# Residual sums of the projection and of the down products: from VectorE to an identity product on TensorE and a copy on ScalarE

**Profile.** How to read it: one execution, slowest core, us unless ns; L and a number is a source line. 1 busy time by engine, 2 the same in 40 slices (tenths; PEclk the granted TensorE clock), 3 DMA queues, 4 the chain that set the end, 5 groups by cost and what they waited for, 6 DMA issues and landing times.

```text
span 175.9 us, 3388 instructions; the slowest of 8 cores (171.0 to 175.9 us)
## 1 busy us (share of the span) xinstructions
PE 140.9 (80%) x1226; PEld 95.8 (54%) x1226; DVE 128.5 (73%) x272; ACT 80.1 (46%) x154; POOL 61.4 (35%) x86
## 2 busy tenths in 40 slices
PE   5839999793599679989898899997998697885512
PEld 5727877471244246676766567787675553342300
DVE  2273758999898772794898887577869589666493
ACT  2112437314959876932353223424202278778300
POOL 8050342959899979910060030404010000001010
PEclk9985999999659999999999999999999999999965
DMA  4892379059000011120000000006002200000011
GB/s 83 224 260 75 78 182 250 17 77 300 2 4 3 5 47 48 30 63 0 0 0 0 0 2 4 0 0 89 4 0 49 48 2 6 2 2 0 6 60 60
DMA packets 14195, 9.14 MB, mean 52 GB/s; under 512 B 3745, under 2 KB 13729, under 8 KB 14178
## 3 DMA queue, kind: packets, MB, share of 16 engines
q1 hardware_dynamic: 10752, 6.36, 15.2%
q10 hardware_dynamic: 3426, 2.56, 5.8%
HBM read 5.18 MB, written 0.52 MB: 32 GB/s over the span
## 4 chain that ended last, share of the span: by engine, by line
PE 30%; issue 21%; DVE 17%; POOL 11%; ACT 9%; DMA 8%; SPq 2%; DVEq 0%; POOLq 0%; ACTq 0%
PE banks L269 7%; ACT probs L790 5%; DVE negmax L1178 5%; DMA q_stack<-m_T 4%; DMA xr<-in_x 4%; PE banks L464 4%; PE banks L235 3%; PE banks L254 3%; PE banks L291 2%; PE banks L245 2%; POOL wf L997 2%; POOL w_grid L1001 2%; POOL w_quantized L1010 2%; POOL wf L983 2%; PE banks L328 2%
## 5 line engine op out<-in xcount | busy, mean ns | idle before, releaser
L1178 DVE TENSOR_REDUCE negmax<-banks 128x2 f32<-128x512 f32 x64 | 40.5, 683 | 10.0 <-PE banks L291 10.0
L790 ACT ACTIVATE probs<-banks 128x512 f32<-128x512 f32 x64 | 34.1, 602 | 12.0 <-PE banks L309 11.9
L464 PE MATMUL banks<-ident 128*128 128x128 f16 x326 | 22.7, 227 | 2.1 <-POOL ident L1039 2.0
L464 PEld LDWEIGHTS banks<-ident 128*128 128x128 f16 x326 | 20.2, 102 | 5.3 <-issue 2.6
L269 PE MATMUL banks<-w_gu,f_qT 128*128 128x352 f32 x64 | 20.1, 462 | 0.7 <-ACT f_qT L698 0.7
L291 PE MATMUL banks<-k_stack,q_stack 48*128 48x256 f16 x128 | 13.0, 285 | 8.5 <-ACT probs L790 5.0
L328 PE MATMUL banks<-probs,v_aug 128*32 128x256 f32 x256 | 18.0, 400 | 2.0 <-ACT oT L823 1.0
L269 PEld LDWEIGHTS banks<-w_gu,f_qT 128*128 128x128 f32 x64 | 11.8, 190 | 6.8 <-ACT f_qT L698 1.2
L309 PE MATMUL banks<-q_stack,k_stack 50*128 50x256 f16 x128 | 12.4, 281 | 3.0 <-DMA q_stack<-m_T 1.9
L1022 POOL TENSOR_TENSOR hq<-h_grid,h_scale 128x704 f32<-128x704 f16 x4 | 5.6, 1408 | 25.6 <-DVE h_grid L76 25.6
L966 POOL TENSOR_TENSOR rstd_L<-var_eps_L,minus_half 128x2 f32<-128x2 f32 x2 | 1.4, 696 | 36.6 <-DVE var_eps_L L1099 36.6
(11 more groups left out here) (131 smaller groups left out, 243.2 us busy)
## 6 DMA issues: line engine op xcount, KB each, us to landing
k_stack<-k_parts SPq DMA_DIRECT2D x24, 64.0 KB, 2.6
q_stack<-q_parts SPq DMA_DIRECT2D x14, 64.0 KB, 3.8
nat_gate<-in_L_ffn_w_down SPq DMA_DIRECT2D x1, 704.0 KB, 5.6
nat_gate<-in_L_ffn_w_gate SPq DMA_DIRECT2D x1, 640.0 KB, 5.4
nat_up<-in_L_ffn_w_up ACTq DMA_DIRECT2D x1, 640.0 KB, 5.9
xr<-in_x SPq DMA_DIRECT2D x2, 256.0 KB, 6.7
out<-y SPq DMA_DIRECT2D x4, 128.0 KB, 1.8
w_kv<-in_L_xattn_kv_w ACTq DMA_DIRECT2D x2, 192.0 KB, 7.9
```

The costliest lines, as they stand in the source:

```text
L464: nc.tensor.matmul(dst[:, 0:P], ident16[:, :], ident16[:, :], start=True, stop=True)
L790: read(nc.scalar.activation(probs[:, h % 8, :], bank_of(name), ACT.Exp, scale=SCALE), name)
L1178: read(nc.vector.tensor_reduce(negmax[l][b][:, :, j, p], bank_of(name).rearrange("p (t k) -> p t k", t=T), AX_X, ALU.max, negate=True), name)
```

**Timings so far.**

| what | value |
|---|---|
| median of 3 runs | 178.5 us (176.53 to 178.59) |
| profiled execution, its own time | 177.74 us |
| its span on the slowest core | 175.9 us |
| PE busy | 140.9 us (80%) |
| DVE busy | 128.5 us (73%) |
| ACT busy | 80.1 us (46%) |
| POOL busy | 61.4 us (35%) |

**Task.**

```python
x = x + _L0_xattn_ref(_layernorm(x), ctx_768, q_w, q_b, kv_w, kv_b, proj_w, proj_b)  # ... out @ proj_w + proj_b
x = x + _L0_ffn_ref(_layernorm(x), w_gate, w_up, w_down)   # fp4 rounding of inputs, weights and hidden rows
x = x + _L1_xattn_ref(_layernorm(x), ctx_768, mask, Wq, Wkv)
x = x + _L1_ffn_ref(_layernorm(x), ternary_weight, bias, act_scale)
```

**Change tried.** The projection's accumulation is opened by a product of the identity with xr[b], and so is that of each down product, so that the bank holds the sum. ScalarE copies the bank back into xr: once for each projection, and once for each down product. In batch 0 the statistics and y are computed from the copied xr; in batch 1, for the down products, VectorE reads the bank for both, and ScalarE's copy waits until y is written. The six sums leave VectorE. The identity product of the projection's first tile and those of the down products stand ahead of the wait for the transposed operand.

```diff
--- before.py
+++ after.py
@@ -371,9 +371,19 @@
 
             def project(b):
 
+                name = f"PJ{b}"
                 pe.wait_ge(sem("loaded_pj"), 16)
-                wait_read(pe, f"OX{b}")
-                tokens(f"PJ{b}", yT[b], w_pj, (P, P), 0)
+                pe.wait_ge(sem(f"xb_ready{b}"), 1)
+                take_bank(pe, name)
+                for t in range(T):
+                    dst = bank_of(name)[:, t * C:(t + 1) * C]
+                    nc.tensor.matmul(dst, ident[:, :], xr[b][:, t, :], start=True, stop=False)
+                    if t == 0:
+                        wait_read(pe, f"OX{b}")
+                    for c in range(KC):
+                        last = nc.tensor.matmul(dst, yT[b][:, c, t * P:(t + 1) * P], w_pj[:, c, :],
+                                                start=False, stop=(c == KC - 1))
+                filled(last, name)
 
             def rows_t(name, src, t):
 
@@ -408,12 +418,16 @@
 
             def down(t, b):
                 name = f"DN{t}{b}"
+                wait_read(pe, f"PJ{b}")
+                take_bank(pe, name)
+                dst = bank_of(name)[:, 0:C]
+                nc.tensor.matmul(dst, ident[:, :], xr[b][:, t, :], start=True, stop=False)
                 for part in range(2):
                     wait_read(pe, f"H{t}{part}{b}")
-                take_bank(pe, name)
-                filled(product(bank_of(name)[:, 0:C],
-                               lambda c: hqT[:, c, t * P:(t + 1) * P],
-                               lambda c: w_dn[:, c, :], range(IC)), name)
+                for c in range(IC):
+                    last = nc.tensor.matmul(dst, hqT[:, c, t * P:(t + 1) * P], w_dn[:, c, :],
+                                            start=False, stop=(c == IC - 1))
+                filled(last, name)
 
             def query1(b):
                 pe.wait_ge(sem(f"Q_y{b}"), T)
@@ -833,6 +847,15 @@
                 nc.scalar.activation(mag[:, cols], xn[:, cols], ACT.Abs, scale=2.0 ** 22
                                      ).then_inc(sem("mag_ready"), 1)
 
+            def projected(b):
+                copy(f"PJ{b}", xr[b][:, :, :], bank_of(f"PJ{b}").rearrange("p (t c) -> p t c", t=T))
+
+            def downed(t, b):
+
+                if b > 0:
+                    act.wait_ge(sem(f"Q_y{b}"), t + 1)
+                copy(f"DN{t}{b}", xr[b][:, t, :], bank_of(f"DN{t}{b}")[:, 0:C])
+
             def silu_of(t, c, b):
                 name = f"G{t}{c}{b}"
                 if b > 0:
@@ -909,6 +932,8 @@
                 if k is not None:
                     weight_part(1, 0, k)
                 attend(0, n)
+                if n == 20:
+                    projected(0)
             bring_table(ACT.Silu)
             attend(0, 23)
             weight_part(1, 1, 0)
@@ -922,18 +947,21 @@
             transposed("OX1", 1)
             quantized(1, 0)
             magnitudes(slice(0, I))
+            projected(1)
             weight(2)
             silu_of(1, 0, 0)
             silu_of(1, 1, 0)
             hidden(0, 0)
             magnitudes(slice(0, T * C))
             quantized(0, 1)
+            downed(0, 0)
             quantized(1, 1)
             magnitudes(slice(0, I))
             for c in range(2):
                 silu_of(0, c, 1)
             hidden(1, 0)
             magnitudes(slice(0, I))
+            downed(1, 0)
             silu_of(1, 0, 1)
             hidden(0, 1)
             silu_of(1, 1, 1)
@@ -944,9 +972,11 @@
             query_fill(1)
             bring_table(ACT.Exp)
             hidden(1, 1)
+            downed(0, 1)
             late_query(0)
             late_query_hi(0)
             late_query_fill(0, (2,))
+            downed(1, 1)
             late_query(1)
             copy_max(1, 0, 0)
             late_query_hi(1)
@@ -1086,11 +1116,17 @@
             def need(n):
                 dve.wait_ge(sem("dve_chain"), n)
 
+            def rows(a):
+                return lambda t: a[:, t, :]
+
+            def downed(b):
+                return (lambda t: bank_of(f"DN{t}{b}")[:, 0:C]) if b > 0 else rows(xr[b])
+
             def deviation(s, src, b, ts=range(T)):
 
                 aggr = []
                 for t in ts:
-                    aggr.append(step(nc.vector.bn_stats(stats[s][b][:, t, :], src[:, t, :])))
+                    aggr.append(step(nc.vector.bn_stats(stats[s][b][:, t, :], src(t))))
                 for n, t in enumerate(ts):
                     need(aggr[n])
                     last = step(nc.vector.bn_aggr(mean_var[s][b][:, t, :], stats[s][b][:, t, :]))
@@ -1106,7 +1142,7 @@
                 need(step(nc.vector.tensor_tensor(rstd_f[s][b][:, cols], rstd[s][b][:, cols], factor, ALU.mult)))
 
             def scaled(s, src, b, t, r):
-                return nc.vector.tensor_scalar(y[b][:, t, :], src[:, t, :], mean_var[s][b][:, t, 0:1],
+                return nc.vector.tensor_scalar(y[b][:, t, :], src(t), mean_var[s][b][:, t, 0:1],
                                                r[:, t:t + 1], ALU.subtract, ALU.mult)
 
             def normalize(s, src, b, meanwhile=lambda: None):
@@ -1207,22 +1243,19 @@
                          name)
                     if l == 1:
                         wait_read(dve, name)
+                        wait_read(dve, f"DN{t}{b}")
                         nc.vector.tensor_tensor(xr[b][:, t, :], xr[b][:, t, :], o_n[b][:, t, :], ALU.add
                                                 ).then_inc(sem(f"x3_ready{b}"), 1)
 
             def add_projection(b):
                 name = f"PJ{b}"
-                dve.wait_ge(sem(f"xb_ready{b}"), 1)
-                wait_filled(dve, name)
-                read(nc.vector.tensor_tensor(xr[b][:, :, :], xr[b][:, :, :],
-                                             bank_of(name).rearrange("p (t c) -> p t c", t=T), ALU.add), name)
                 wait_read(dve, name)
-                deviation("F", xr[b], b)
+                deviation("F", rows(xr[b]), b)
 
             def normalize_input(b):
                 dve.wait_ge(sem(f"F_rstd{b}"), 1)
                 for t in range(T):
-                    scaled("F", xr[b], b, t, rstd["F"][b]).then_inc(sem(f"F_y{b}"), 1)
+                    scaled("F", rows(xr[b]), b, t, rstd["F"][b]).then_inc(sem(f"F_y{b}"), 1)
 
             def scale_down(src, n, scales, cols):
                 fp4_scaled(nc.vector, step, need, src, n, scales, xn[:, cols]).then_inc(sem("xn_ready"), 1)
@@ -1278,32 +1311,30 @@
                 meanwhile()
                 round_off(h_grid[t][:, :], slice(0, I)).then_inc(sem(f"h_grid_ready{b}"), 1)
 
-            def add_down(t, b):
-                name = f"DN{t}{b}"
-                wait_filled(dve, name)
-                read(nc.vector.tensor_tensor(xr[b][:, t, :], bank_of(name)[:, 0:C], xr[b][:, t, :], ALU.add), name)
-
             def spread1(b, ts=range(T)):
 
                 for t in ts:
-                    wait_read(dve, f"DN{t}{b}")
-                deviation("Q", xr[b], b, ts)
+                    if b > 0:
+                        wait_filled(dve, f"DN{t}{b}")
+                    else:
+                        wait_read(dve, f"DN{t}{b}")
+                deviation("Q", downed(b), b, ts)
 
             def query1(b, ts=range(T)):
 
                 factors("Q", b, m_f[b][:, ts[0]:ts[-1] + 1], ts, ts[0] + 1)
                 for t in ts:
-                    scaled("Q", xr[b], b, t, rstd_f["Q"][b]).then_inc(sem(f"Q_y{b}"), 1)
+                    scaled("Q", downed(b), b, t, rstd_f["Q"][b]).then_inc(sem(f"Q_y{b}"), 1)
 
             def integers(b, meanwhile):
 
                 dve.wait_ge(sem(f"x3_ready{b}"), T)
-                deviation("L", xr[b], b)
+                deviation("L", rows(xr[b]), b)
                 meanwhile()
                 factors("L", b, asc_inv[:, 0:1].to_broadcast([P, T]))
                 for t in range(T):
                     l_y = y[b][:, t, :]
-                    need(step(scaled("L", xr[b], b, t, rstd_f["L"][b])))
+                    need(step(scaled("L", rows(xr[b]), b, t, rstd_f["L"][b])))
                     need(step(nc.vector.tensor_scalar(l_y, l_y, MAGIC, -MAGIC, ALU.add, ALU.add)))
                     nc.vector.tensor_scalar(l_x[b][:, t, :], l_y, -127.0, 127.0, ALU.max, ALU.min
                                             ).then_inc(sem(f"l_x_ready{b}"), 1)
@@ -1331,9 +1362,9 @@
             nc.vector.memset(step_bias[:, :], 23.0 * math.log(2.0) - STEP_EXP * STEP_AT[0]
                              ).then_inc(sem("step_bias_set"), 1)
             dve.wait_ge(sem("loaded_x0"), 16)
-            normalize("P", xr[0], 0)
+            normalize("P", rows(xr[0]), 0)
             dve.wait_ge(sem("loaded_x1"), 16)
-            normalize("P", xr[1], 1, lambda: parts_lo("k", 0, 0))
+            normalize("P", rows(xr[1]), 1, lambda: parts_lo("k", 0, 0))
             parts_lo("q", 0, 0)
             weight_amax(0, "gate")
             weight_scale(0)
@@ -1370,23 +1401,20 @@
             normalize_input(1)
```

(5 more changed lines are left out.)

**Predicted.** In the feed-forward stage VectorE and TensorE hand work to each other, and the lane handing over last sets the time. Terms +0.4, +0.7, +0.2 and zero sum to +1.3 us, giving 179.8 us, range 177.5 to 181.8 us.

**Effect.** Change in run time: +2.9%.

The changed kernel took 182.85 us (median of 4 runs, 182.60 to 191.86), the kernel before 177.51 us beside it (176.21 to 178.59). The ratio is 1.0294, with a 95% interval of 1.0229 to 1.0360: slower by about 5 us. Some executions are longer because some cores run at a lower granted clock; every ratio here leaves them out while the medians beside it count them, the highest of these four runs is one of them, and so are three of the four of the kernel with the bank released early, which therefore has no ratio.

What follows compares the result with a forecast made beforehand.

Steps and rivals of the forecast that it cites:

- the last down product, put at zero: Last down product, feed-forward stage: 0.42 us of sum saved, 0.48 us of product added, net zero.
- The first projection costs +0.4 us: First projection: one identity product fits ahead of the transposed-rows wait, one does not; 0.60 us copy replaces 0.69 us sum.
- The second projection costs +0.7 us: Second projection: its copy stands behind ScalarE's magnitudes, so VectorE goes on at about 88.7 instead of 88.0 us.
- The down products of the first sequence cost +0.2 us: Batch 0 down products: identity products cost +0.2 us, one partly hidden by waits; removing the first sum gives nothing.

**Why the prediction was wrong.**

The prediction gave 179.8 us, with a range up to 181.8 us, and called a loss of more than 2% unlikely. The kernel took 182.85 us, 2.9% more than before. The direction was right, the size was a quarter of what came: +1.3 us forecast, +5.3 us measured.

**The step that failed: the last down product, put at zero (0.42 us of sum saved, 0.48 us of product added).** The prediction priced the exchange of a sum for a product and left out that the change also moved the release of a PSUM bank. This is the main cause of the loss. The seven banks are taken in turn, and the bank of the last down product (tile 1 of sequence 1) is needed again by the scores of head pair 5 in layer 1. Before, VectorE's sum read and released it at once. Afterwards the release was ScalarE's copy, which had to wait for y, the normalized rows, and stood behind two DMA issues of 1.44 us. TensorE waited 2.33 us, and behind the wait its granted clock fell to 0.50 (1.2 instead of 2.4 GHz): four products that take 1.13 us took 2.04. From the statistics of that tile to the first outputs of layer 1 the median core needed 28.80 us instead of 26.19. This is shown, not argued: with only the release moved to ScalarE, and no product added to TensorE, the same stretch took 28.61 us; with all eight identity products kept and the bank released early it took 25.96 us. With the wait filled by small products, so that the clock stayed up, it took 26.85 us. So about 1.95 of the 2.61 us are the clock, and 0.66 us the late start.

The prediction asked which engine does the sum and how long it takes. It did not ask who frees the bank and who takes it seven fills later, though the order of the program before the change gave both. The trace shows what the new order does: y was ready at 132.14 us, and the copy started at 133.41 us, when the DMA issues ahead of it in ScalarE's order had ended (133.31 us). The Trainium skill, "PSUM — Partial Sum Buffer", section "Engine vs sequencer instructions", says that ScalarE's queue is strict FIFO, and the trace agrees. The Trainium skill, "Perfetto Trace Analysis", section "Matmuls", wants independent groups in different banks, so that emptying one overlaps the matmuls of the next. The trace of before agrees: the bank was free at 129.58 us, and the scores came at 130.47 us without a wait. The 2.33 us are the price where the emptying comes too late for the number of banks.

**The exchange itself, and a tile without a term.** As an exchange of one sum for one product the zero was right: with only this product changed, the stretch from the first maxima of layer 1 to its statistics took 5.88 us against 5.90. In the full change the same stretch took 6.49 us. The +0.6 us come from tile 0 of this sequence, for which the prediction had no term, and again mostly from a bank: the transposes of the late query wait 0.72 us for ScalarE's copy of that tile's down sum, and follow the first maxima of the layer by 2.49 us instead of 1.86. About 0.14 us of this is y, which VectorE reads from the bank in 0.55 instead of 0.41 us. The stretch stayed at 6.51 us when the last down product was put back. I take this from the trace; no run took that release alone away.

**"The first projection costs +0.4 us."** It cost +0.71 us. The overlap was wrong: the first of the two identity products was to fit ahead of the wait for the transposed rows, and there was no wait left. ScalarE had copied these rows by 64.93 us, and TensorE was busy with products of the values until it came to the projection at 65.56 us (changed kernel, slowest core):

```profile
64.33 0.60 ACT L712 ACTIVATE yT<-banks 128x512 f32<-128x512 f32 x1
64.55 1.07 PE L328 MATMUL banks<-probs,v_aug 128*32 128x256 f32 x16
65.56 0.70 PE L380 MATMUL banks<-xr,ident 128*128 128x256 f32 x2
```

So both products count: the projection took TensorE 2.86 us instead of 1.99, and the copy in place of the sum gave about 0.17 us of that back. The trace of before had it already: the rows were copied by 66.56 us, and TensorE, without a wait, came to the projection at 67.18 us.

**"The second projection costs +0.7 us."** It cost +0.78 us, and by the mechanism that was named: the copy stood behind the magnitudes, and VectorE idled 1.34 us until 87.86 us:

```profile
87.24 0.58 ACT L712 ACTIVATE xr<-banks 128x512 f32<-128x512 f32 x1
87.86 0.75 DVE L1129 BATCH_NORM_STATS2 stats_F<-xr 128x6 f32<-128x256 f32 x2 [1.34 <-ACT xr L712]
```

With the projections changed alone both terms were the same, +0.71 and +0.78 us.

**"The down products of the first sequence cost +0.2 us."** They cost nothing: from the statistics behind the second projection to those behind the down products, 22.01 us against 22.05. The sum of the first of them had stood ahead of a wait of VectorE for the magnitudes, as forecast (that wait went from 0.59 to 0.92 us), and in the second a wait of 0.39 us for ScalarE's copy took the place of a sum of 0.42 us.

**The range.** By the medians of the cores all stretches from the first output rows on add up to 4.76 us. About 0.6 us of the measured 5.3 us is not assigned to a step. The time is that of the slowest core, and there two things that no step explains nearly cancel: the slowest core of the changed kernel reached its first output rows 1.7 us earlier than that of the kernel before (62.2 against 63.9 us), and needed 19.36 us instead of 18.07 for the last stretch, from the first outputs of layer 1 to the last VectorE instruction, with a clock that fell 7 us into it instead of 13. A second core of the changed kernel shows the same (19.40 us), and so does one core each with the bank released early and with the late release alone; the other cores of all runs took 18.0 to 18.1 us. No experiment asked what sets this off. No case in the prediction had the clock in it. The clock was 1.00 throughout this stage on seven of the eight cores of the kernel before, the slowest among them; on core 3 it fell to 0.50 behind a wait of 2.15 us, so the trace of before held the warning, and so did the small filler products that the program has there. The Trainium skill, "TensorE: Matmul & The Clock Gate", part 1, puts it as "the default state is throttled, and activity releases the throttle"; the clock of 0.50 behind the wait, and of 1.00 with the wait filled, agree with it.

**What to carry to other kernels.**

When an operation on a shared buffer moves to another engine, look first at the release of the buffer: what stands ahead of it in the new engine's order (a DMA issue counts), and who takes the buffer next, as many fills later as there are buffers. If a reader must be late, let an early copy free the buffer; here 0.4 us of copy saved 2.8 us. On TensorE price a new wait together with what the clock does behind it: here that was three times the cost of the late start itself. Look for this on all cores of the trace and not on the slowest alone, as the kernel before showed such a fall on one core only.

**What the runs showed of the hardware.**

- The same wait had different prices on the cores of one run, in which only the release of the bank was moved. Behind a wait of 2.2 to 2.3 us the clock did not fall on one core (the stretch took 26.79 us) and fell on the other seven (28.1 us and more; 29.82 and 30.18 us where it fell a second time, 10 us later). With the wait filled by small products it fell on no core, and the cores agreed within 0.4 us; with only the release moved they were 3.4 us apart.
- A DMA issue is not free for the engine that issues it. Two issues held ScalarE for 1.32 to 1.44 us on the cores of the changed kernel; four issues took 3.75 us on its slowest core, and 2.56 us on a core of the kernel before. One of the four took 1.86 us there, where the same issue took 0.60 to 0.69 us in the kernel before; no run shows why. It is not what cost the 2.6 us: with the bank released early one issue took 1.4 to 2.1 us on seven of the eight cores, and the stretch behind it still took 25.96 us; with only the release moved, no issue took over 1 us on seven of the eight cores, and the stretch took 28.61 us.
- VectorE read a bank at the same price as SBUF for the statistics (0.43 us for 128x256 in both), but not for y: 0.54 us from the bank, 0.41 us from SBUF.
